# Expert rows in wide and narrow slots, W1 split on the chip, smaller first pieces

### What does this kernel compute?

```python
x = x + xattn(layernorm(x), ctx, ctx, mask, Wq, bq, Wk, bk, Wv, bv, Wo, bo)
h = layernorm(x).reshape(-1, 256)                 # T = 2048 rows
probs = softmax(h @ Wg)                           # 8 experts
vals, idx = top_k(probs, 2)
cw = zeros((T, 8)).at[arange(T)[:, None], idx].set(vals / (sum(vals) + 1e-9))
act = silu(einsum('th,ehf->tef', h, W1) + b1)     # F = 1024
y = einsum('tef,efh->teh', act, W2) + b2
out = einsum('te,teh->th', cw, y) + 0.1 * (silu(h @ Ws1 + bs1) @ Ws2 + bs2)
x = x + out.reshape(8, 256, 256)
```

### What was edited?

The 39 blocks become 16 slots of 256 rows (wide) and 7 of 128 (narrow), in the order W W W W N and then W W N six times. An expert's blocks are paired into wide slots; a single block takes a narrow slot, or a half-used wide one where wide slots are left. In a wide slot the up product runs in three rounded passes over 256 columns, and ScalarE and VectorE split W1 for it, out of two homes (`w1_raw`) into two split pairs. Narrow slots keep the plain fp32 product, with one home for W1 and one for the split W2, loaded for each. Computing the places takes about 20 more small VectorE operations. Up products use four banks and down products three. At the start, the first pieces of Wk and Wq are quarters instead of halves, x is loaded in two parts, fewer warming matmuls run, and two low parts of the shared expert move from GpSimd to VectorE.

```diff
+    for w in range(NW):
+        SEQ.append((True, w))
+        if w >= 3 and w % 2:
+            SEQ.append((False, (w - 3) // 2))
...
-        w1_home = [t[:, :].rearrange("p (k f) -> p k f", k=KC) for t in (wq_raw, w1b1, wo_raw, w1b3)]
+        w1_raw, w1_low, w1_high = ([cols(t, F) for t in ts] for ts in ((wq_raw, wo_raw), (wq_lo, wo_lo), (wq_hi, wo_hi)))
...
+        def load_w1(eng, w):
+            e = eng.value_load(ebi[0:1, 0, w:w + 1], min_val=0, max_val=NE - 1)
+            eng.dma_start(w1_raw[w % 2], w1[bass.ds(e, 1), :, :].rearrange("a (k p) n -> p (a k) n", p=P)).then_inc(w1_in[w % 2], 16)
...
             @block.scalar
...
+                def w1_hi(w, k):
+                    act.wait_ge(w1_in[w % 2], 16 * (w // 2 + 1))
+                    nc.scalar.activation(w1_high[w % 2][:, k, :], w1_raw[w % 2][:, k, :], ACT.Copy).then_inc(s["w1_hi"], 1)
...
+                def next_loads(n):
+
+                    wide, j = SEQ[n]
+                    act.wait_ge(s["g1"], UNIT0[n + 1])
+                    if wide and j + 2 < NW:
+                        load_w1(act, j + 2)
+                    if not wide and j + 1 < NN:
+                        load_w1n(act, j + 1)
...
-                for i in range(NBLK):
-                    if i + 1 < NBLK:
-                        silu(i + 1)
-                    if i + 2 < NBLK:
-                        rows_t(i + 2)
-                    if i + U + 1 < NBLK:
-                        load_w1(i + U + 1)
-                    if i + AHEAD < NBLK:
-                        load_rows(i + AHEAD)
+                for n in range(NS):
+                    if n + 1 < NS:
+                        wide, w = SEQ[n + 1]
+                        if wide and w + 1 < NW:
+                            for k in range(KC):
+                                w1_hi(w + 1, k)
+                        silu(n + 1)
+                        next_loads(n + 1)
+                    if n + 2 < NS:
+                        rows_t(n + 2)
+                    if n and not SEQ[n - 1][0] and SEQ[n - 1][1] + 1 < NN:
+                        act.wait_ge(s["g2"], n)
+                        load_w2n(act, SEQ[n - 1][1] + 1)
+                    for q in range(TILE0[n] + AHEAD, min(TILE0[n + 1] + AHEAD, NBLK)):
+                        load_rows(q)
...
             @block.vector
...
+                def w1_lo(w):
+                    for k in range(KC):
+                        dve.wait_ge(s["w1_hi"], KC * w + k + 1)
+                        nc.vector.tensor_tensor(w1_low[w % 2][:, k, :], w1_raw[w % 2][:, k, :], w1_high[w % 2][:, k, :].bitcast(F32),
+                                                ALU.subtract).then_inc(s["w1_lo"], 1)
...
             @block.tensor
...
+                def expert_up(n):
+                    wide, j = SEQ[n]
+                    if wide:
+                        pe.wait_ge(s["w1_lo"], KC * (j + 1))
+                        pe.wait_ge(s["xsT_l"], j + 1)
+                    else:
+                        pe.wait_ge(s["w1n_in"], 16 * (j + 1))
+                        pe.wait_ge(s["xsT_h"], n + 1)
+                    for u in range(UNIT0[n + 1] - UNIT0[n]):
+                        wait_unit(n, u)
+                        for c in range(2 if wide else 4):
                             for k in range(KC):
-                                last = nc.tensor.matmul(bank_h[h][:, c * P:(c + 1) * P], w1_home[i % U][:, k, f * P:(f + 1) * P],
-                                                        xsT[:, i % 2, k, :], start=k == 0, stop=k == KC - 1)
+                                if wide:
+                                    f = 2 * u + c
+                                    last = three(bank_u[u][:, c * WR:(c + 1) * WR], lambda lo: (w1_low if lo else w1_high)[j % 2][:, k, f * P:(f + 1) * P],
+                                                 lambda lo: (xsT_lo if lo else xsT_hi)[:, n % 2, k, :], k == 0, k == KC - 1)
+                                else:
+                                    f = 4 * u + c
+                                    last = nc.tensor.matmul(bank_u[u][:, c * P:(c + 1) * P], w1n[:, k, f * P:(f + 1) * P],
+                                                            xsn[:, k, :], start=k == 0, stop=k == KC - 1)
                         last.then_inc(s["g1"], 1)
...
-        for name, h in (("k", 0), ("q", 0), ("v", 0), ("v", 1), ("q", 1), ("k", 1)):
+        for name, h, part in (("k", 0, 2), ("q", 0, 2), ("v", 0, 1), ("v", 1, 1), ("q", 1, 2), ("k", 1, 2), ("q", 1, 1), ("k", 1, 1)):
```

More of the change, by code:

```diff
@@ L48, in xattn_moe_kernel @@
     MASKED = -1e30
-    U = 4
     XU = 16
-    YW = 3
+    YW = 4
+    NW, NN, WR = TILES, NE - 1, 2 * P
+    SEQ = []
+    for w in range(NW):
+        SEQ.append((True, w))
+        if w >= 3 and w % 2:
+            SEQ.append((False, (w - 3) // 2))
+    NS = len(SEQ)
+    assert NS == NW + NN
+    TILE0 = [sum(2 if w else 1 for w, _ in SEQ[:n]) for n in range(NS + 1)]
+    UNIT0 = [sum(4 if w else 2 for w, _ in SEQ[:n]) for n in range(NS + 1)]
+    SLOT_OF = [n for n in range(NS) for _ in range(TILE0[n], TILE0[n + 1])]
+    ROWS = [r for wide, j in SEQ for r in ((2 * j, 2 * j + 1) if wide else (2 * NW + j,))]
+    WIDE_AT = [n for n in range(NS) if SEQ[n][0]]
+    NARROW_AT = [n for n in range(NS) if not SEQ[n][0]]
     WCOLS = KC * HD
@@ L171, in xattn_moe_kernel @@
         blocks = sb("blocks", [P, NE], F32, am)
[L172 to L175, removed]
+        rs = {n: sb("rs_" + n, [P, NE], F32, am) for n in ("pairs", "odd", "pairs_in", "odd_in", "fits", "wide", "wide_in", "wide_end", "wide_at",
+                                                           "have", "narrow", "narrow_in", "narrow_at", "rows", "first", "jump")}
+        room = sb("room", [P, 1], F32, am)
+        cmpb = sb("cmpb", [P, NS, NE - 1], F32, am)
+        ebf = sb("ebf", [P, NS], F32, am)
         place = sb("place", [P, 2, TILES], I32, am)
@@ L307, in _ @@
                 sp.dma_start(masku[:, :, :], m_v[:, 0:GT, :]).then_inc(s["mask_in"], 16)
-                for i in range(2, 7):
+                for i in range(2, 9):
                     load_piece(i)
@@ L339, in _ @@
                 sp.wait_ge(s["ebready"], 1)
-                for i in range(U):
-                    e = sp.value_load(ebi[0:1, 0, i:i + 1], min_val=0, max_val=NE - 1)
-                    sp.dma_start(w1_home[i], w1[bass.ds(e, 1), :, :].rearrange("a (k p) n -> p (a k) n", p=P)).then_inc(w1_in[i], 16)
+                for w in range(2):
+                    load_w1(sp, w)
                 store(1)
@@ L347, in _ @@
                 sp.wait_ge(s["scat"], 2 * TILES * 16)
-                for i in range(AHEAD):
-                    sp.dma_start(xs[:, i, :], slots[i * P:(i + 1) * P, :]).then_inc(xs_in[i], 16)
+                for q in range(AHEAD):
+                    sp.dma_start(xs[:, q, :], slots[ROWS[q] * P:(ROWS[q] + 1) * P, :]).then_inc(xs_in[q], 16)
                 sp.wait_ge(s["half"], G)
@@ L464, in _ @@
                     if n == 0:
-                        for i in (4, 5):
+                        for i in (6, 7):
                             piece_lo(i)
@@ L492, in hidden_lo @@
                                             ALU.subtract).then_inc(s["h_lo_pool"], 1)
[L493 to L497, removed]
+                for n in range(DVE_LO, POOL_LO):
                     hidden_lo(n)
+                    if n in (5, 8):
+                        add_bs2(G - 1, (n - 5) // 3)
                 pool.wait_ge(s["placed"], 1)
@@ L511, in _ @@
                 pool.wait_ge(s["outst"], 16 * G)
-                for i in range(NBLK):
[L513 to L522, removed]
+                for n in range(NS):
+                    for q in range(TILE0[n], TILE0[n + 1]):
+                        pool.wait_ge(s["yw_s"], q + 1)
+                        if n:
+                            pool.wait_ge(s["added"], 16 * TILE0[n])
+                        pool.wait_ge(s["nopped"], q + 1)
+                        nc.gpsimd.tensor_tensor(nop[:, :], nop[:, :], nop[:, :], ALU.add).then_inc(s["nopped"], 1)
+                        nc.gpsimd.indirect_dma_start(
+                            out=out_f, out_offset=bass.IndirectOffsetOnAxis(ap=xs[:, q % XU, C:C + 1].bitcast(U32), axis=0),
+                            in_=yw[:, q % YW, :], in_offset=None, bounds_check=last_token, oob_is_err=False,
+                            compute_op=ALU.add).then_inc(s["added"], 16)
                 pool.wait_ge(s["added"], 16 * NBLK)
@@ L729, in _ @@
                 statistics(ln2_stat(G - 1))
+                for n in range(DVE_LO):
+                    hidden_lo(n)
                 ln2(G - 1)
@@ L787, in _, with running @@
                 link(nc.vector.tensor_copy(blocks[:, :], cnti[:, :]))
-                link(nc.vector.tensor_tensor_scan(ends[:, :], ones8[:, :], blocks[:, :], 0.0, ALU.mult, ALU.add))
-                link(nc.vector.tensor_tensor(starts[:, :], ends[:, :], blocks[:, :], ALU.subtract))
```

(150 more changed lines are left out.)

189 lines of the change are left out of this document (114 added, 75 removed).

### What did one profiled run look like?

How to read it: one execution, slowest core, us unless ns; L and a number is a source line. 1 busy time by engine, 2 the same in 40 slices (tenths; PEclk the granted TensorE clock), 3 DMA queues, 4 the chain that set the end, 5 groups by cost and what they waited for, 6 DMA issues and landing times. The chain is left out here.

```text
span 661.1 us, 14536 instructions
## 1 busy us (share of the span) xinstructions
PE 625.2 (95%) x4943; PEld 557.1 (84%) x4943; DVE 297.7 (45%) x667; ACT 362.1 (55%) x1146; POOL 302.4 (46%) x338
## 2 busy tenths in 40 slices
PE   6999899999998999898999989999999999999992
PEld 5776697669766977686899889999999999999992
DVE  4376527752777256653723413333333333333331
ACT  3678518761776258546425626464646464646560
POOL 3876428863687449346347702222223222332332
PEclk9999999999999999999999999999999999999997
DMA  8792252446234533200076379889798879886520
GB/s 276 221 263 65 88 155 81 144 144 190 86 113 156 163 128 129 64 1 1 32 296 204 131 223 343 270 272 297 224 287 250 281 238 290 278 254 205 146 27 2
DMA packets 67585, 115.99 MB, mean 175 GB/s; under 512 B 8668, under 2 KB 38140, under 8 KB 67388
## 3 DMA queue, kind: packets, MB, share of 16 engines
q1 hardware_dynamic: 45868, 65.29, 31.1%
q10 hardware_dynamic: 14400, 40.97, 17.7%
q0 software_dynamic: 7248, 8.81, 6.9%
HBM read 82.34 MB, written 33.62 MB: 175 GB/s over the span
## 5 line engine op out<-in xcount | busy, mean ns | idle before, releaser
L1015 ACT ACTIVATE hbT<-bank_s,b_col 128x128 f32<-128x128 f32 x312 | 89.2, 368 | 107.2 <-PE bank_s L1337 104.4
L903 ACT ACTIVATE pr<-bank_s,nmax 128x120 f32<-128x120 f32 x256 | 88.4, 372 | 45.5 <-DVE nmax L590 45.5
L828 DVE TENSOR_TENSOR hh_lo<-hbT,hh_hi 128x512 fp32r<-128x512 f32 x78 | 54.0, 693 | 130.6 <-ACT hh_hi L1020 130.6
L415 POOL TENSOR_TENSOR pr<-pr,rsum 128x480 f32<-128x480 f32 x64 | 62.7, 987 | 71.1 <-DVE rsum L594 71.1
L518 POOL TENSOR_TENSOR nop<-nop 128x1 f32<-128x1 f32 x39 | 8.6, 220 | 184.6 <-issue 135.1
L240 PE MATMUL bank_m<-aT_hi,hh_hi 128*128 x312 | 90.4, 290 | 0.8 <-DVE yb L842 0.8
L241 PE MATMUL bank_m<-aT_lo,hh_hi 128*128 x312 | 87.3, 280 | 0.0
L242 PE MATMUL bank_m<-aT_hi,hh_lo 128*128 x312 | 87.1, 279 | 0.0
L1337 PE MATMUL bank_s<-xsT,w1b 128*128 128x128 f32 x608 | 71.0, 275 | 1.3 <-ACT hbT L1015 1.3
L1337 PEld LDWEIGHTS bank_s<-xsT,w1b 128*128 128x128 f32 x608 | 69.5, 192 | 1.5 <-issue 1.5
L519 POOL DMA_INDIRECT out_dram<-yw,xs x39 | 62.7, 1607 | 16.5 <-POOL nop L518 15.6
(11 more groups left out here) (259 smaller groups left out, 1542.3 us busy)
## 6 DMA issues: line engine op xcount, KB each, us to landing
w1b<-in_L_ffn_W ACTq DMA_DIRECT2D x17, 1024.0 KB, 6.6
wq_raw<-in_L_ffn_W ACTq DMA_DIRECT2D x9, 1024.0 KB, 6.2
wo_raw<-in_L_ffn_W ACTq DMA_DIRECT2D x9, 1024.0 KB, 6.9
praw<-in_L_ffn_W SPq DMA_DIRECT2D x32, 256.0 KB, 2.8
w2s<-zg_hi SPq DMA_DIRECT2D x32, 256.0 KB, 3.6
w2s<-zg_lo SPq DMA_DIRECT2D x32, 256.0 KB, 3.9
aT_hi<-w2s SPq DMA_DIRECT2D x32, 256.0 KB, 5.7
aT_lo<-w2s SPq DMA_DIRECT2D x32, 256.0 KB, 6.9
```

Source lines behind the costliest of these rows:

```text
L415: nc.gpsimd.tensor_tensor(pt, pt, rsum[:, n % 2, h, :].rearrange("p (t a) -> p t a", a=1).broadcast_to([P, GT, SK]), ALU.mult).then_inc(s[ ...
L828: nc.vector.tensor_tensor(hh_lo[:, i % 2, q, :], hbT[:, i % 2, q, :], hh_hi[:, i % 2, q, :].bitcast(F32), ALU.subtract).then_inc(s["hh_lo_ ...
L903: last = nc.scalar.activation(pr[:, n % 2, h, t, :], bank_s[h][:, t * SK:(t + 1) * SK], ACT.Exp, bias=nmax[st], accum_out=ssum[st])
L1015: last = nc.scalar.activation(hbT[:, i % 2, f, :], bank_h[h][:, c * P:(c + 1) * P], ACT.Silu, bias=b1_col[:, i % 2, f:f + 1])
```

### What were the times without the change?

| what | value |
| --- | --- |
| time, median of 3 runs | 677.5 us (667.46 to 678.02) |
| profiled execution | 662.84 us, its span in the trace 661.1 us |
| TensorE busy | 625.2 us, 95% of the span |
| weight load of TensorE | 557.1 us, 84% |
| ScalarE busy | 362.1 us, 55% |
| GpSimd busy | 302.4 us, 46% |
| VectorE busy | 297.7 us, 45% |
| granted clock of TensorE | 0.993 |

### What did the forecast say?

TensorE, without a gap in the expert stretch, was taken as the bound. 29 us saved, less 16 for ScalarE's waits, less 2 for placing, plus 2 to 3, took 13 to 14 off 677.5: 663 us, range 648 to 677.

### Did it help?

Change in run time: +1.9%.

The changed kernel takes 678.64 us (median of 10, 674.83 to 680.59) against 667.56 us for the kernel before (median of 10, 662.58 to 678.02). The ratio is 1.019, 95% interval 1.016 to 1.023: slower by about 2%. Some executions of the kernel before are over 1.5% longer than its fastest, which no trace here explains, and a ratio compares only the fast executions of the two kernels, so it differs a little from the ratio of the medians.

The account below looks back on a forecast made before the run.

Parts of the forecast that it names:

- a narrow slot in between hides most of the load: Expert stage, ScalarE's W1 load: each later triple of wide, wide, narrow loses only about 1 us.
- The mechanism itself: ScalarE finishes a wide slot's silu, issues the next W1 load and waits at once before another wide slot; 16 us lost.
- A step from wide to wide: Expert stage: ScalarE's load, copies and silu take 15.1 us against TensorE's 11.4 us.
- The three early steps: First wide-to-wide steps of the expert stage: ScalarE's wait for W1 loses about 11 us in all.
- The way to the other side: W1 loads land in 9 us, sharing the queue with split W2: 2.4 us more at some 13 steps, about 677 us.
- The gain on TensorE: Expert stage: 16 wide slots save 256 TensorE records, 29 us; two blocks fall from 13.2 to 11.4 us.
- Placing: Ahead of the scatter: some 20 tiny VectorE operations, 3.5 us, of which about 2 us lost.
- The smaller first pieces: At the kernel's start, smaller first pieces may return 2 to 3 us.

### Why was the prediction wrong?

The main cause of the slowdown is a wait in ScalarE's program: where one wide slot follows another, ScalarE waits, ahead of a silu that is ready, to split the next W1, whose load it had issued only after the silu before. It stood idle ahead of splits for 58 us in the expert stage, and TensorE, which waits for the copies of rows that stand behind this wait, idled 29.4 us of that stage (3.0 us before) and ran many records behind its gaps at half clock. With nothing but the order of that split against silu changed (ScalarE's high part, and VectorE's low part with it), the kernel took 643.0 us instead of 678.6 us, a ratio to the kernel before of 0.967 instead of 1.019; TensorE's idle time fell to 5.8 us, and the same records took 9.4 us less.

The prediction was 663 us, a gain of 13 to 14 us from 677.5 us; the measured change is about 2% the other way, 11 us by the medians. The 677.5 us was the median of the three executions then known, and ten give 667.6 us: from there the same gain would have meant 654 us, so the mechanism was off by about 25 us and not only by the 16 us between 663 and 678.6. Step by step:

- **The step that failed worst: "a narrow slot in between hides most of the load", so that each later triple of wide, wide, narrow loses about 1 us.** That made 2 x 11.4 + 6.6 + 1 = 30.4 us for a triple. Four of the six took 36.5 to 36.9 us, and all six together 212.0 us; with the split moved behind silu where a wide slot follows a wide one they took 30.3 to 31.1 us each, 184.4 us together. A narrow slot does hide the load for the wide slot behind it, but each triple also has a wide slot behind a wide one, where nothing hides it. ScalarE's and TensorE's chains were added up apart, as if only the larger counted. But the narrow slot's rows are copied by ScalarE behind its late silu, TensorE waits for that copy (4.16 us from 504.5), and then ScalarE's next silu waits for TensorE's up product (3.82 us before 512.4): the two alternate, and the delays add.
- **The mechanism itself was foreseen**: ScalarE's wait behind a wide slot, in program order. A step from wide to wide was put at 15.1 us, with a load of 6.6 us, the median of the kernel before. One of the later ones took 17.0 us (490.72 to 507.72), with 9.4 us from the load's issue to the first copy, 2.8 us over the estimate. The three early steps, put at 15.1 us each and a loss of 11 us, took 15.8, 12.7 and 12.8 us and cost TensorE one gap of 7.6 us and some 1.5 us of slow records behind it (an estimate, 15 records in 3.3 us instead of 1.8); that term was about right.
- **The way to the other side** was that loads of the narrow slots' W2 make a W1 load 9 us long. The length came near (8.3 us), the reason didn't hold: with six of the seven loads of that W2 left out, the load landed in 8.1 instead of 8.3 us. Its price was added up wrong, too: 2.4 us at 13 steps is 31 us, which gives about 695 us and not 677. The range ended at that same 677 us. (Another slip is small: 11 us and six times 1 us make 17, not 16.)
- **The clock** was left out of the sum. Behind the 7.6 us gap it was granted at 0.50, and behind the 4.16 us gap a narrow slot's 32 records took 5.4 us instead of 3.7. The stage paid 9.4 us more of busy time than the reordered kernel did for the same records.
- **The gain on TensorE** was put at 29 us for 256 records fewer. It was about 22 us, by an estimate from rows. The mean of 0.114 us was charged for every record, but the kinds differ: in the kernel before, the 32 records of a plain up product take 3.57 us until the next transpose, 0.112 us each; in the kernel after, the 48 rounded ones of a wide slot take 5.75 us at full clock, 0.120 us each. Two plain products less one rounded one: 7.14 - 5.75 = 1.39 us, times 16. The rounded passes do bring a gain: with the plain product put back into the wide slots, and no split, the kernel took 652.7 us, and with the split well placed 643.0 us.
- **Placing** was charged 2 us. No cost shows: the scatter began at 331.4 us instead of 338.4, the first expert transpose ran at 383.1 instead of 388.2.
- **The smaller first pieces** were credited 2 to 3 us. The first scores began at 14.8 us instead of 17.4, 2.6 us, as forecast; by the last scores the lead was 4.8 us (267.4 against 272.2). Where the further 2 us came from in the attention wasn't isolated.

So the sum was 13 to 14 us of gain, as 29 less 16 less 2 plus 2 to 3. In its place stand, in the traces, 5 us gained ahead of the experts and about 22 us gained in records, and against that, 26.4 us more of idle time (29.4 less 3.0), about 13 us of records at the low clock (an estimate, what is left of the stage's 17.5 us longer: 17.5 + 22 - 26.4 = 13.1), and 1.3 us at the end.

### What carries over to other kernels?

An engine that issues a load and waits for it in the same program order must have other ready work between the two; put the wait behind the work that others need, and look at each kind of neighbour, since the place that is right behind a long step is wrong behind a short one. When two engines feed each other, follow one round of both together instead of comparing two sums, and charge a gap of some microseconds on TensorE with the slow records that follow it. When one change bundles a good idea with a new wait, as here, an experiment that reorders alone can bring out the gain: the same instructions took 643.0 instead of 678.6 us.

### What did the runs show of the hardware that was not expected?

- Loads of W1 of the same size and queue landed in 8.3 us (median, into `wq_raw`) or 5.1 us (into `wo_raw`), issued at different points of the slot cycle; the first hardly changed when 12 MB of loads that fly at other times were left out (8.1 us). The cause is open.
- A rounded matmul record of 256 columns took 0.120 us, a record of the plain fp32 product of 128 columns 0.112 us (48 records in 5.75 us, 32 in 3.57), so the record count alone overstated what the rounded passes save by about 7 us.
- After gaps of 2.6 to 7.6 us in the changed kernel TensorE's granted clock fell to about 0.50 and its records ran slow for some microseconds more: from 414 to 416 us, behind the longest gap, 11 records against 19 at full clock.
